# Two attention stages that read back expert rows: order of the first steps, of the fed x, of the norm scales, and the layout of a marking transfer

### What does this kernel compute?

```python
x = x + tanh(g_xattn[0]) * L0_xattn(layernorm(x), ctx_1024, ctx_1024)
x = x + tanh(g_ffn[0])   * L0_ffn(x)              # top 2 of 8 experts, and a shared one
x = x + tanh(g_xattn[1]) * L1_xattn(layernorm(x), ctx_1024, ctx_1024, mask)   # linear attention
x = x + tanh(g_ffn[1])   * L1_ffn(x)              # top 1 of 8 experts
x = x + tanh(g_xattn[2]) * L2_xattn(layernorm(x), ctx_1024, ctx_1024, mask)
x = x + tanh(g_ffn[2])   * L2_ffn(x)              # top 1 of 8, capacity 768
x = x + tanh(g_xattn[3]) * L3_xattn(layernorm(x), ctx_1024, ctx_1024, masks)
x = x + tanh(g_ffn[3])   * L3_ffn(x)
```

### What does the change do?

Four things. (1) In the fed stages, the clearing of buffers on GpSimd (`clear`) moves to the very start, the keys and values of tile 0 are made before the fed `x` is there, and the first four tiles' scales are made on VectorE but for the power (`first_scales`, `first_power`). (2) `feed_x` of the later groups runs two rounds earlier than before, and three rounds before its use by `old_stats`; its fetch moves with it. (3) `new_scales` moves one round later, out of the round of `norm_scales`; the rows for the feed-forward (`ROWS_FROM`) follow one round later. (4) The marks go out with `(p t) d` in place of `(t p) d`, so that each partition writes one contiguous piece.

```diff
-    ROWS_FROM = 21
+    ROWS_FROM = 22
...
-                if fed and n % 4 == 0 and 8 <= n:
-                    fetch(n // 4 + 2) if n // 4 + 2 < NB // 4 else None
+                if fed and n % 4 == 2 and 6 <= n < 4 * NBLK - 12:
+                    fetch(n // 4 + 3)
...
+            def first_scales():
+                dve.wait_ge(stats_old, BLOCK)
+                four = slice(0, BLOCK)
+                moments(nc, dve, first_part, 0, core.stats[:, 0:BLOCK * 6], core.mean[:, four], core.var[:, four], core.half_sum[:, four], core.half_gap[:, four])
+                nc.vector.tensor_scalar(core.var[:, four], core.var[:, four], EPS, None, ALU.add).then_inc(norm_ready, 1)
+
             for b in STEPS:
                 if fed and b == STEPS[0]:
+                    prepare()
+                    out_bias()
                     place_of_padding()
                     keys_on(0)
                 if fed and there(b + 7):
                     old_stats(b + 7)
+                if fed and b + 7 == BLOCK - 1:
+                    first_scales()
...
+            def first_power():
+                pool.wait_ge(norm_ready, 1)
+                nc.gpsimd.tensor_tensor(core.rstd[:, 0:BLOCK], core.var[:, 0:BLOCK], core.minus_half[:], ALU.pow).then_inc(norm_ready, 1)
+
+            clear()
             for b in STEPS:
-                if b == -3:
-                    clear()
-                if there(b + 1):
+                if fed and b == -7:
+                    spread_k(0)
+                if there(b + 1) and (b + 1 > 0 or not fed):
                     spread_k(b + 1)
...
-                if there(b - 5) and (b - 5) % 4 == 3 and b - 5 < NB - 1:
-                    new_scales((b - 5) // 4)
-                if fed and there(b + 8) and (b + 8) % 4 == 0:
-                    feed_x((b + 8) // 4)
                 if fed and there(b + 7) and (b + 7) % 4 == 3:
-                    norm_scales((b + 7) // 4)
+                    norm_scales((b + 7) // 4) if b + 7 > 3 else first_power()
+                if there(b - 9) and (b - 9) % 4 == 0 and b - 9 < NB - BLOCK:
+                    new_scales((b - 9) // 4)
+                if fed and b == -8:
+                    feed_x(0)
+                if fed and b == -4:
+                    feed_x(1)
+                if fed and 8 <= b + 10 < NB and (b + 10) % 4 == 0:
+                    feed_x((b + 10) // 4)
...
             for b in STEPS:
+                if fed and b == STEPS[0]:
+                    mix_bias()
+                    keys_values(0)
                 scores(b, 0, b - 2)
-                if there(b + 1):
+                if there(b + 1) and (b + 1 > 0 or not fed):
                     keys_values(b + 1)
+                if fed and b == -1:
+                    queries(0)
...
-                empties.append((core.rows_in[l][at * P:(at + n) * P, :].rearrange("(t p) d -> p t d", p=P),
+                empties.append((core.rows_in[l][at * P:(at + n) * P, :].rearrange("(p t) d -> p t d", p=P),
```

More of the change, by code:

```diff
@@ L131, in two_pass_attention @@
     fed = raw is not None
-    back_in, x_part, x_fed, stats_old, scale_part, norm_ready, key_part, key_ready = [sem(f"back_in{k}") for k in range(4)], sem("x_part"), sem("x_fed"), sem("stats_old"), sem("scale_part"), sem("norm_ready"), sem("key_part"), sem("key_ready")
+    back_in, x_part, x_fed, stats_old, scale_part, norm_ready, key_part, key_ready, first_part = [sem(f"back_in{k}") for k in range(4)], sem("x_part"), sem("x_fed"), sem("stats_old"), sem("scale_part"), sem("norm_ready"), sem("key_part"), sem("key_ready"), sem("first_part")
     new_part, new_ready, rows_ready, rowsT_ready, rowsT_out, logit_ready, logit_out = sem("new_part"), sem("new_ready"), sem("rows_ready"), sem("rowsT_ready"), sem("rowsT_out"), sem("logit_ready"), sem("logit_out")
@@ L295, in _ @@
                     new_row(2 * (b - ROWS_FROM) + 1)
-                if b == -3:
+                if not fed and b == -3:
                     prepare()
-                if b == -2:
+                if not fed and b == -2:
                     out_bias()
@@ L366, in norm_scales @@
                 nc.gpsimd.tensor_tensor(var, st[:, :, 2], st[:, :, 5], ALU.add).then_inc(scale_part, 1)
-                wait(pool, scale_part, 7 * g + 2)
+                wait(pool, scale_part, 7 * g - 5)
                 nc.gpsimd.tensor_tensor(gap, gap, gap, ALU.mult).then_inc(scale_part, 1)
                 nc.gpsimd.tensor_scalar(mean, mean, 0.5, None, ALU.mult).then_inc(scale_part, 1)
-                wait(pool, scale_part, 7 * g + 5)
+                wait(pool, scale_part, 7 * g - 2)
                 nc.gpsimd.tensor_scalar(gap, gap, 0.25 * D, None, ALU.mult).then_inc(scale_part, 1)
-                wait(pool, scale_part, 7 * g + 6)
+                wait(pool, scale_part, 7 * g - 1)
                 nc.gpsimd.tensor_tensor(var, var, gap, ALU.add).then_inc(scale_part, 1)
-                wait(pool, scale_part, 7 * g + 7)
+                wait(pool, scale_part, 7 * g)
                 nc.gpsimd.tensor_scalar(var, var, 1.0 / D, EPS, ALU.mult, ALU.add).then_inc(norm_ready, 1)
@@ L411, in keep_k_v @@
                 wait(act, kv_ready, n + 1)
-                if there(n + 1):
+                if there(n + 1) and (n > 0 or not fed):
                     wait(act, xT_ready, n + 2)
@@ L442, in _ @@
                     exponentials(b - 2, 1)
-                if there(b + 1):
+                if fed and b == STEPS[0]:
+                    keep_k_v(0)
+                if there(b + 1) and (b + 1 > 0 or not fed):
                     keep_k_v(b + 1)
@@ L488, in keys_values @@
                 wait(pe, ctx_in[n % 4], (n // 4 + 1) * 16)
-                wait(pe, xnT_out, n + 1)
+                if n > 0 or not fed:
+                    wait(pe, xnT_out, n + 1)
                 wait(pe, v_out, n)
@@ L498, in turn_x @@
                 wait(pe, xnT_out, n)
-                wait(pe, v_out, n - 1)
+                wait(pe, v_out, 1 if fed and n == 0 else n - 1)
                 nc.tensor.transpose(proj[:, 384:512], core.xn[n % 2][:], core.ident[:]).then_inc(xT_ready, 1)
@@ L551, in project_out, with mix_bias @@
                 nc.tensor.matmul(O[:, 256:384], core.oT[:], w.wo[:], start=True, stop=True).then_inc(y_ready, 1)
+            def mix_bias():
+                pe.wait_ge(bvb_ready, 1)
+                nc.tensor.matmul(O[:, 256:384], B.bvb[:], w.wo[:], start=True, stop=True).then_inc(bo_mixed, 1)
             for b in STEPS:
+                if fed and b == STEPS[0]:
+                    mix_bias()
+                    keys_values(0)
                 scores(b, 0, b - 2)
-                if there(b + 1):
+                if there(b + 1) and (b + 1 > 0 or not fed):
                     keys_values(b + 1)
+                if fed and b == -1:
+                    queries(0)
                 if there(b + 2):
@@ L562, in _ @@
                     project_out(b - 4)
-                if b == -1:
-                    pe.wait_ge(bvb_ready, 1)
-                    nc.tensor.matmul(O[:, 256:384], B.bvb[:], w.wo[:], start=True, stop=True).then_inc(bo_mixed, 1)
+                if not fed and b == -1:
+                    mix_bias()
                 scores(b, 1, b - 2)
-                if there(b + 1):
+                if there(b + 1) and (b + 1 > 0 or not fed):
                     queries(b + 1)
@@ L590, in turned_attention @@
     x_biased, x_new, stats_new = sem("x_biased"), sem("x_new"), sem("stats_new")
-    back_in, x_part, x_fed, stats_old, scale_part, norm_ready, key_part, key_ready = [sem(f"back_in{k}") for k in range(4)], sem("x_part"), sem("x_fed"), sem("stats_old"), sem("scale_part"), sem("norm_ready"), sem("key_part"), sem("key_ready")
+    back_in, x_part, x_fed, stats_old, scale_part, norm_ready, key_part, key_ready, first_part, kv_first = [sem(f"back_in{k}") for k in range(4)], sem("x_part"), sem("x_fed"), sem("stats_old"), sem("scale_part"), sem("norm_ready"), sem("key_part"), sem("key_ready"), sem("first_part"), sem("kv_first")
     B = core.two
@@ L612, in _ @@
                     fetch(n + 1)
-                if n % 4 == 0 and 8 <= n:
-                    fetch(n // 4 + 2) if n // 4 + 2 < NB // 4 else None
+                if n % 4 == 2 and 6 <= n < 4 * NBLK - 12:
+                    fetch(n // 4 + 3)
                 wait(sp, projected, n - 3)
@@ L636, in keys_values @@
             def keys_values(n):
-                wait(dve, projected, n + 1)
+                if n == 0:
+                    dve.wait_ge(kv_first, 1)
+                    dve.wait_ge(key_part, 1)
+                else:
+                    wait(dve, projected, n + 1)
                 wait(dve, kz_out, n)
@@ L684, in keys_on, with first_scales @@
                 nc.vector.tensor_scalar(core.key_neg[:, part], core.key_on[:, part], -1.0, NEG, ALU.add, ALU.mult).then_inc(key_ready, 1)
+            def first_scales():
+                dve.wait_ge(stats_old, BLOCK)
+                four = slice(0, BLOCK)
```

(39 more changed lines are left out.)

### What did one profiled run look like?

How to read it: one execution, slowest core, us unless ns; L and a number is a source line. 1 busy time by engine, 2 the same in 40 slices (tenths; PEclk the granted TensorE clock), 3 DMA queues, 4 the chain that set the end, 5 groups by cost and what they waited for, 6 DMA issues and landing times. The chain is left out here.

```text
span 1619.2 us, 39934 instructions
## 1 busy us (share of the span) xinstructions
PE 1232.0 (76%) x14170; PEld 1000.4 (62%) x14170; DVE 1007.6 (62%) x2413; ACT 785.2 (48%) x2251; POOL 665.2 (41%) x1017
## 2 busy tenths in 40 slices
PE   4899997865999077650657899996089399999878
PEld 3778886545998066550645777775089266666546
DVE  5678884533665657641446777795056489999733
ACT  1545552323665056520433444442066289999842
POOL 3233430673455036506565644641635534443100
PEclk9999997887999579855887999997599589999989
DMA  7950000112221320001332000000131100000001
GB/s 183 229 100 13 14 4 1 45 50 57 70 69 57 109 93 21 1 1 46 98 110 110 17 23 12 11 4 7 47 123 56 59 23 17 17 12 9 2 14 39
DMA packets 100915, 79.83 MB, mean 49 GB/s; under 512 B 11632, under 2 KB 94576, under 8 KB 99824
## 3 DMA queue, kind: packets, MB, share of 16 engines
q1 hardware_dynamic: 91760, 58.86, 14.2%
q0 software_dynamic: 8960, 18.43, 3.4%
HBM read 46.71 MB, written 30.55 MB: 48 GB/s over the span
## 5 line engine op out<-in xcount | busy, mean ns | idle before, releaser
L408 ACT ACTIVATE big<-bankS 128x1024 f32<-128x1024 f32 x128 | 131.1, 1024 | 218.0 <-PE bankS L482 218.0
L1598 POOL DMA_INDIRECT outputs<-big,places x152 | 146.3, 963 | 160.6 <-DVE big L1631 148.1
L1648 ACT ACTIVATE key_on<-bankS,b 128x128 f32<-128x128 f32 x528 | 152.9, 367 | 85.6 <-PE bankS L1666 85.4
L1611 DVE COPY big<-w_big 128x512 f32 (+1 forms) x152 | 60.7, 400 | 198.1 <-PEq L1528 84.8
L210 DVE TENSOR_REDUCE xnT<-bankS 128x8 f32<-128x1024 f32 x128 | 156.4, 1222 | 32.8 <-PE bankS L475 32.6
L475 PE MATMUL bankS<-kz,two 32*128 32x256 f32 x1024 | 155.1, 422 | 12.7 <-ACT two L437 5.1
L482 PE MATMUL bankS<-two 32*128 32x256 f32 x1024 | 150.3, 409 | 6.2 <-issue 5.1
L786 ACT ACTIVATE big<-big,top 128x128 f32<-128x128 f32 x512 | 152.9, 389 | 4.3 <-DVE top L656 4.3
L1666 PE MATMUL bankS<-key_on,big 128*128 128x128 f32 x1056 | 150.5, 284 | 4.6 <-issue 1.8
L1520 POOL DMA_INDIRECT rows_in<-key_neg,slots x128 | 123.5, 965 | 70.2 <-issue 37.8
L1660 PE MATMUL bankT<-ident,big 128*128 128x128 f32 x152 | 43.1, 288 | 136.8 <-DMA big<-rows_in 136.0
(11 more groups left out here) (333 smaller groups left out, 3209.3 us busy)
## 6 DMA issues: line engine op xcount, KB each, us to landing
big<-rows_in SPq DMA_DIRECT2D x38, 258.0 KB, 2.8
rows_in<-key_neg SPq DMA_DIRECT2D x5, 1548.0 KB, 13.6
ctxT<-in_ctxT SPq DMA_DIRECT2D x96, 64.0 KB, 1.8
w_big<-in_w SPq DMA_DIRECT2D x2, 2304.0 KB, 18.7
big<-outputs SPq DMA_DIRECT2D x8, 512.0 KB, 4.1
back<-outputs SPq DMA_DIRECT2D x16, 256.0 KB, 3.6
w_big<-in_w SPq DMA_DIRECT2D x2, 2048.0 KB, 11.3
outputs<-big,places POOLq DMA_INDIRECT x152
```

What stands on the lines that cost most here:

```text
L408: nc.scalar.activation(B.probsT[n % 2][:, pair * 1024:(pair + 1) * 1024], ST[:], ACT.Exp).then_inc(expd, 1)
L1598: nc.gpsimd.indirect_dma_start(core.outputs, bass.IndirectOffsetOnAxis(ap=core.places[:, t:t + 1], axis=0), X.y[:, t % 8 * D:(t % 8 + 1) * ...
L1648: last = nc.scalar.activation(X.hT[t.in8 % 4][:, k * P:(k + 1) * P], S[t.slot][:, k * P:(k + 1) * P], w.act, bias=w.b1[:, bass.ds(e * C + ...
```

### How long did it take before?

| | |
|---|---|
| time, median of 3 | 1625.47 us (1622.83 to 1626.24) |
| the profiled execution: time, span | 1620.97 us, 1619.2 us |
| TensorE, VectorE, ScalarE, GpSimd busy, share of the span | 76%, 62%, 48%, 41% |
| layer 0's attention, 120 to 200 us: TensorE busy, granted clock | 79.93 of 80.00 us, 1.00 |
| layer 0's attention, 40 to 120 us: TensorE busy, DMA share | 72.48 of 80.00 us, 0.88 |
| marks: a full transfer, five of them, issue to landing | 1548 KB, 13.6 us |
| layer 2's attention, 862 to 1098 us: TensorE, VectorE busy | 214.65, 178.07 of 236.00 us |
| there, VectorE waited for `feed_x` before `old_stats` | 23.5 us in 6 waits |
| layer 3's attention, 1290 to 1500 us: VectorE, ScalarE busy | 200.62, 198.09 of 210.00 us |
| layer 3's attention: first `norm_x` on VectorE | at 1274.53, 2.92 us long |
| layer 3's attention: first score product, first `add_bias` | at 1283.38, at 1287.21 us |

### What happened to the run time?

Run time went down by 2.6%.

The kernel takes 1582.08 us (median of 4 runs, 1571.63 to 1584.18) against 1624.15 us for the kernel before (4 runs, 1617.41 to 1626.24): ratio 0.9735, 95% interval 0.9683 to 0.9787, so some 42 us less. The profiled execution has a span of 1579.8 us against 1619.2.

A forecast was written before the change was run, and what follows sets the result against it. It took layer 2's long rounds, where GpSimd's piled work held VectorE and TensorE, as the main loss. Long rounds 23, starts 5 and 5, marks 6, later rows -1 sum to 38 us won: 1587 us, range 1575 to 1603.

The forecast's parts named there:

- the long rounds: Layer 2's attention: every fourth round stretched by three pieces of GpSimd work; some 27 us lost, 23 us taken as won.
- the marks: Layer 0's attention: context loads stand behind marks, stretched rounds lose some 9 us; contiguous pieces were to win 6 us.
- the two starts: Starts of layer 2's and layer 3's attention: clearing no longer holds the first norm_x; about 5 us won in each.
- the later rows: Rows for the feed-forward one round later: a cost of about 1 us in two stage ends together.
- The strongest way to be slower: GpSimd's feed holds VectorE's scale instructions 1 to 3 us in most rounds, marks hold context loads longer: near 1632 us.

### Why was the prediction right, and which of its terms were off?

It forecast 1587 us (1575 to 1603); 1582.08 us was measured. Direction, size and main cause held. Of the five terms, those for the long rounds and the marks were too small, by 3.5 and 4.5 us, and those for the two starts too large, by 2 to 4 us together; the loss by the later rows is hardly seen. So part of the nearness is luck: the errors partly cancel.

The main cause is the long rounds of layer 2's attention. The prediction took 23 us for them, of some 27 us: four groups that lost about 6 us each, as GpSimd made new scales, fed x and made norm scales in one round while VectorE waited for the fed x, and two early ones of 1.4 us. Measured: 26.5 us of the 39.4 us between the two profiled spans (24 rounds in 151.65 in place of 178.14 us). Of the early rounds, ahead of these 24, one fell from 7.74 to 6.34 us, and the very first stayed (7.75 and 7.73 us). With only these rounds changed the 24 rounds took 151.66 us and the kernel 1603.54 us, ratio 0.9821 (0.9773 to 0.987). The reason given holds with one addition: it is the sum of the three pieces. With x alone fed earlier 22.2 of the 26.5 us came back; with only the new scales moved and x fed as late as before, 20.9 us. The two remedies overlap. One part of the overlap is seen in the windows: of the 26.5 us, 17.3 stood in four rounds of 10.65 to 10.67 us and 8.3 in the rounds behind them, of 7.89 to 9.39 us, in which TensorE was busy throughout at a granted clock of 0.77 to 0.91 in place of 1.00. With either remedy alone the clock stayed at 1.00 and no long round followed. How much of the 8.3 us is the clock, and how much work left over from the long round, was not taken apart.

The marks were forecast at 6 us, of 9 us of stretched rounds. This is the most mis-sized term. Layer 0's attention gained 10.5 us between the two profiled executions, of which 8.7 us are the rounds, all of the stretching and not two thirds of it, and 1.8 us the time to its first bias, which the sum had left out. With the marks alone changed it took 203.05 us; five traces with the old marks had 213.45 to 219.78 us (mean 216.1) and the three with the new ones 202.92 to 204.88 us (mean 203.6), so the gain is 8.6 us at the least and some 12 us by the means. The mechanism held: the context loads stood behind the marks, with single issues of SyncE behind a mark of up to 21.11 us before and 0.44 us at the same place after.

The starts were forecast at 5 us in layer 2's attention and 5 us in layer 3's. Clearing no longer holds the first `norm_x` for 3 us, but the first scores came only 2.3 and 1.7 us sooner. The step that failed: the prediction said that feeding the second group beside the first tiles takes some of the 5 us back, and still put the whole 5 us into the sum. VectorE works its list in order, and the fifth tile's statistics, which wait for the second feed, stood ahead of the first `norm_x` for 3.51 us. With that order turned round the first scores came 1.5 us sooner still, in both stages (1.53 and 1.44 us). By the seventh bias the new start of layer 2 is worth 2.8 to 3.5 us against kernels that differ in it. In layer 3 it is 6.7 us between the two profiled executions, but the kernel before had a round of 11.23 us there at a granted clock of 0.83, where the changed kernel had 8.66 us at 1.00. Against kernels with the same round the new start is worth 3.4 to 4.5 us by the sixth bias: 61.22 against 64.65 us with the long round, 57.93 against 61.63 to 62.41 us with the short one. With the starts of both stages alone the kernel took 1620.14 us, ratio 0.9934 (0.9897 to 0.9971), beside 1630.03 us for the kernel before.

The later rows were forecast at 1 us in two stage ends. They are there as 0.38 us in layer 2's (0.71 us from the last statistics to the moments in place of 0.33 us). Most of the 4.9 us that layer 2's end lost between the two profiled executions is not the change's: over eight traces that stretch took 180.11 to 187.48 us, with means of 184.3 us with the later rows and 183.7 us without, and the kernel before had the shortest, with a granted clock of 1.00 and 0.77 where the changed kernel had 0.78 and 0.59. That the clock alone makes the difference was read, not tested.

The strongest way to be slower did not come. With feeding in an otherwise plain round the first scale instruction starts 0.09 us after GpSimd's bias and ahead of the feeding, and the round stays at 6.32 us; layer 3's later rounds took 186.62 us against 186.65. At the start of layer 2's attention such holds are there: a `norm_x` issued 0.13 us behind a feeding operation of 1.26 us took 1.22 us in place of 0.33.

The three parts timed alone (ratios 0.987, 0.9821 and 0.9934) would give 0.963 together; all at once gave 0.9735 (0.9683 to 0.9787). The parts and the whole were timed beside the kernel before at 1630.03 and at 1624.15 us; what of the gap is interaction stays open.

### What carries over to other kernels?

Where a stage has one long round in every few, list what an engine off the critical path does in just that round: the sum of pieces that are each small decides, and moving either of two out can win four fifths of moving both, so their gains must not be added. Count the round behind a long one with it: here it held a third of the loss. Before a start is counted as won, read the in-order list of the engine behind it for an instruction that waits for the next thing. Compare more than two traces per stage before a difference of some 5 us is put down to a change: here single stages differed by that much at different granted clocks, with the same instructions.

### What did the runs show of the hardware?

The granted clock at a stage's start comes to full speed (1.00, 2.4 GHz) from the lower level (0.50, 1.2 GHz) at quite different points in kernels with the same instructions there. In layer 2's attention the kernel before was at 1.00 from 859.6 to 861.6 us, fell to 0.50 from 863.6, and was back at 1.00 from 873.6 us, 32 us behind its first fetch; the kernel with the marks alone changed had 0.50 throughout until some 40 us behind its fetch. By the seventh bias it was 5.2 us behind (69.20 against 64.04 us). Ahead of the early rise TensorE had run seven matrix products in 16 us at 0.50, then nine in the 2 us in which the clock rose (0.62 on average). What the engine did ahead does not tell the cases apart: the kernel with only the new scales moved and the kernel with only the marks changed both ran five products in the first 16 us behind the first fetch (1.34 and 1.33 us busy) and eleven in the next 2 us (2.00 us busy); in the one the clock was at 1.00 right after, in the other still at 0.50, and by the seventh bias they were at 64.43 and 69.20 us.

Pieces of 516 bytes in the marks ran at half the rate of contiguous ones of 12,384 bytes (24 tiles of 516): 13.6 us against 7.0 us for 1548 KB, that is 117 and 226 GB/s by these times (1548 x 1024 bytes over each), beside other traffic. The Trainium skill's page DMA: Bandwidth & Descriptors (section Specifications) puts the least transfer for line rate at 512 B; at 516 B this trace does not agree. The same page of the Trainium skill (section How a descriptor splits into AXI transactions) says that a piece which does not start on a 256 B boundary begins with a transaction from the boundary below; rows 516 B apart mostly don't, and the lower rate agrees with it in direction; that this is the cause of the half no run here shows.

A `tensor_scalar` of VectorE that takes 0.33 us took 3.43 us when it was issued as GpSimd started seven buffer clearings back to back (2.91 and 0.55 us); it ended 0.08 us behind the last of them. The Trainium skill's page SBUF — State Buffer (section Who interferes with whom) says that such an instruction in a two-port mode and a GpSimd instruction block each other for the whole of the one that came first. The hold agrees, though it lasted over all seven clearings and not over one; that the `tensor_scalar` ran in such a mode no trace here shows.
